# The first scan of a two-layer attention kernel in seven steps a head instead of eight

**Profiler page.** How to read it: one execution, slowest core, us unless ns; L and a number is a source line. 1 busy time by engine, 2 the same in 40 slices (tenths; PEclk the granted TensorE clock), 3 DMA queues, 4 the chain that set the end, 5 groups by cost and what they waited for, 6 DMA issues and landing times. The chain is left out here.

```text
span 5411.8 us, 110188 instructions
## 1 busy us (share of the span) xinstructions
PE 4664.0 (86%) x34502; PEld 2226.5 (41%) x34502; DVE 4333.3 (80%) x23224; ACT 4036.6 (75%) x5196; POOL 1157.8 (21%) x2648
## 2 busy tenths in 40 slices
PE   5788788999798999979888999997999799988776
PEld 2444334353343535334343534444353343534222
DVE  4458888879978897888889788887878988887772
ACT  1457677879687797868769787876879688787763
POOL 2121122222122222212222222222222122121110
PEclk7889899999999999989999999999999899999887
DMA  4322222223123232322313232222223222121110
GB/s 114 76 71 56 60 63 55 71 59 81 50 63 72 52 74 61 77 53 62 74 44 80 57 77 60 68 69 52 71 60 78 54 62 69 41 61 29 34 28 19
DMA packets 356332, 332.20 MB, mean 61 GB/s; under 512 B 102073, under 2 KB 313148, under 8 KB 355710
## 3 DMA queue, kind: packets, MB, share of 16 engines
q1 hardware_dynamic: 355710, 324.84, 24.5%
HBM read 217.54 MB, written 107.13 MB: 60 GB/s over the span
## 5 line engine op out<-in xcount | busy, mean ns | idle before, releaser
L942 DVE MAX8 cand<-s 128x8 f32<-128x67 f32 (+1 forms) x12288 | 1990.2, 223 | 116.5 <-ACT s L894 67.7
L913 ACT ACTIVATE prob<-wide 128x1024 f32<-128x1024 f32 (+1 forms) x1792 | 1779.2, 1025 | 389.2 <-PE wide L635 187.5
L1028 DVE TENSOR_REDUCE part<-score 128x1 f32<-128x512 f32 (+1 forms) x2048 | 1123.1, 564 | 393.4 <-PE score L594 263.5
L681 PE MATMUL att<-prob,v 128*9 128x256 f32 (+1 forms) x14336 | 1104.7, 388 | 27.1 <-ACT prob L913 25.4
L635 PE MATMUL wide<-q,k_att 128*128 128x256 bf16 (+1 forms) x6656 | 1019.8, 280 | 101.0 <-ACT s L894 52.7
L894 ACT ACTIVATE s<-wide 128x1024 f32<-128x1024 f32 (+1 forms) x1024 | 843.3, 845 | 282.7 <-DVEq L1081 149.8
L903 ACT ACTIVATE below<-wide 128x1024 bf16<-128x1024 f32 (+1 forms) x832 | 828.4, 1024 | 127.5 <-PE wide L635 119.6
L594 PE MATMUL score<-k_scan,q 128*128 128x512 bf16 (+1 forms) x2048 | 667.6, 350 | 203.4 <-DVE part L1028 162.7
L635 PEld LDWEIGHTS wide<-q,k_att 128*128 128x128 bf16 (+1 forms) x6656 | 582.4, 100 | 557.6 <-ACT s L894 144.4
L1270 POOL TENSOR_SCALAR flag<-cand,ends 128x24 bf16<-128x24 f32 x512 | 179.4, 350 | 2471.3 <-DVE ends L967 2222.9
L657 PE MATMUL wide<-below,minus_ident 128*128 128x512 bf16 (+1 forms) x1664 | 504.3, 386 | 96.7 <-ACT below L903 85.5
(11 more groups left out here) (161 smaller groups left out, 5166.4 us busy)
## 6 DMA issues: line engine op xcount, KB each, us to landing
k_scan<-k_stack SPq DMA_DIRECT2D x512, 150.1 KB, 2.7
k_stack<-split_b SPq DMA_DIRECT2D x576, 128.0 KB, 2.4
k_att<-k_stack SPq DMA_DIRECT2D x384, 192.0 KB, 3.4
ctxT<-in_ctx_dram SPq DMA_DIRECT2D x32, 800.5 KB, 5.2
q_stack<-split_b SPq DMA_DIRECT2D x192, 64.0 KB, 2.1
q<-q_stack SPq DMA_DIRECT2D x128, 96.0 KB
self_stack<-split_b SPq DMA_DIRECT2D x192, 64.0 KB, 2.1
k_self<-self_stack SPq DMA_DIRECT2D x64, 96.0 KB
```

The lines of the kernel that those rows point to most:

```text
L681: r = tensor.matmul(att[32 * j:32 * j + HD + 1, 0:S], v[0:kc, c, j0 * HG + j, :], m.prob[n % 3][0:kc, j * S:(j + 1) * S], start=(c == 0), ...
L913: scalar.activation(pr[0:kc, :], ps[0:kc, :], ACT.Exp, scale=SCALE).then_inc(sem["wide_done"], 1)
L942: i = vector.max(cand[:, :, c], s[:, KCUT[c]:KCUT[c + 1]])
L1028: vector.tensor_reduce(m.part[:, QT * hh + qt, c:c + 1], score[i % 2][:, 0:wd], AX.X, ALU.max).then_inc(sem["score_max"], 1)
```

**Starting point.**

- time, median of 3 (lowest to highest): 5408.14 us (5399.8 to 5412.83)
- the profiled execution, time and span: 5413.86 us, 5411.8 us
- TensorE products, busy: 4664.0 us (86%)
- VectorE, busy: 4333.3 us (80%)
- ScalarE, busy: 4036.6 us (75%)
- GpSimd, busy: 1157.8 us (21%)
- mean granted clock of TensorE, share of full speed: 0.944

**Computes.**

```python
# first attention
scores = jnp.einsum('bhqd,bhkd->bhqk', q, k) / jnp.sqrt(jnp.float32(D_K))
attn = jax.nn.softmax(scores, axis=-1)
ctx = jnp.einsum('bhqk,bhkd->bhqd', attn, v)
...
# second attention, TOPK = 32
top_scores, top_idx = jax.lax.top_k(scores, eff_k)
w = jax.nn.softmax(top_scores, axis=-1)
```

**Modification.** The first scan has seven steps a head: six of 512 keys, three for each of the two query tiles, and one in which the last 65 keys of both tiles are computed by two products into columns 0 to 64 and 65 to 129 of one bank. One maximum instruction over (2 x 65) writes both tiles' fourth partial maximum. Sixteen of the 128 places of `n0` and of `n0_max` in a period are taken out of the two engines' lists, at positions spread over the period, and the numbers in `LAG` are set to match; the relative order of all other steps is kept. The waits that named step 7 name the last step. The load of the next head's keys (`k_scan`) waits for the last step, as before.

```diff
@@ -25,6 +25,10 @@
 KC = 24
 KCUT = [round(c * NK / KC) for c in range(KC + 1)]
 BANK = 512
+
+BANKS = NK // BANK
+REST = NK - BANKS * BANK
+SCANS = QT * BANKS + 1
 SCALE = float(1.0 / np.sqrt(HD))
 EPS = 1e-5
 NEG = -3.0e38
@@ ORDER and LAG @@
-        cut_add c1 pv.1 n0 c1 pv.1 c1 row_turn.0 c1 s_1 n0 s_1 n0 cut_add n0 cut_add w_k.1 pv.1 s_1*2 pv.1 n0*2
-        cut_add n0 cut_add s_1 pv.1 flag s_1 pv.1 cut_add n0 cut_add n0 c1 pv.1 c1 pv.1 c1 n0 c1 n0 s_1 s_0 n0 cut_add
...
+        cut_add c1 pv.1 n0 c1 pv.1 c1 row_turn.0 c1 s_1 n0 s_1 cut_add n0 cut_add w_k.1 pv.1 s_1*2 pv.1 n0*2 cut_add
+        n0 cut_add s_1 pv.1 flag s_1 pv.1 cut_add n0 cut_add n0 c1 pv.1 c1 pv.1 c1 n0 c1 s_1 s_0 n0 cut_add n0 pv.1
...
     dve="""
-        rank n0_max rank n0_all rank n0_max*2 rank n0_max rank n0_max rank n0_max rank n0_max rank n0_max rank check
-        n0_max rank n0_max rank n0_max rank n0_max rank n0_max rank n0_max rank n0_max rank o_norm.1 n0_max rank check
...
+        rank n0_max rank n0_all rank n0_max*2 rank n0_max rank*2 n0_max rank n0_max rank n0_max rank check n0_max rank
+        n0_max rank n0_max rank n0_max rank*2 n0_max rank n0_max rank o_norm.1 n0_max rank check n0_max least rank
...
 LAG = dict(
     pe={
-        "cut_add": 216, "c1": 244, "pv.1": 217, "n0": 255, "row_turn.0": 9, "s_1": 215, "w_k.1": 9, "flag": 62,
+        "cut_add": 216, "c1": 244, "pv.1": 217, "n0": 223, "row_turn.0": 9, "s_1": 215, "w_k.1": 9, "flag": 62,
...
     dve={
-        "rank": 491, "n0_max": 257, "n0_all": 9, "check": 62, "o_norm.1": 17, "least": 16, "x_add.1": 5,
+        "rank": 491, "n0_max": 225, "n0_all": 9, "check": 62, "o_norm.1": 17, "least": 16, "x_add.1": 5,
...
@@ -120,25 +124,24 @@
         c1_out*2 att_copy.2 exp_0 c1_out row_minus.1 w_k_out.1 exp_0*2 c1_out exp_0*8 c1_out*2 att_copy.0 c1_out cut*2
         exp_1*2 c1_out w_k_out.1 cut*2 exp_1*2 cut*2""",
     dve="""
-        rank n0_max rank n0_all rank n0_max*2 rank n0_max rank n0_max rank n0_max rank n0_max rank n0_max rank check
-        n0_max rank n0_max rank n0_max rank n0_max rank n0_max rank n0_max rank n0_max rank o_norm.1 n0_max rank check
-        n0_max least rank n0_max rank n0_max rank n0_max x_add.1 rank ln_stats.z n0_max ln_aggr.z rank ln_scale.z
-        n0_max rank n0_max rank check n0_max rank n0_max rank n0_max o_norm.0 rank n0_max rank n0_max route_best.z
-        rank n0_max rank x_add.0 n0_max ln_stats.v route_pick.z rank n0_max ln_aggr.v rank check n0_max rank n0_max
-        ln_scale.v rank z_add n0_all rank n0_max*2 rank n0_max rank n0_max route_best.v rank n0_max rank z_add check
-        z_max n0_max route_pick.v z_max rank*4 n0_max z_max rank*2 v_add rank n0_max z_max rank v_add n0_max
-        ln_stats.w check n0_max least n0_max*2 rank n0_max*2 rank ln_aggr.w rank*2 n0_max*2 ln_scale.w rank*2 v_add
-        rank*2 v_add check n0_max*2 o_norm.1 rank n0_max*2 rank*3 n0_max*2 v_add n0_max*2 rank v_add rank n0_max rank
-        n0_max z_max rank check n0_max z_max v_add n0_max v_add x_add.v ln_stats.u z_max ln_aggr.u n0_max rank
-        ln_scale.u rank o_norm.0 z_max n0_max rank*2 o_norm.2 n0_max*2 n0_all n0_max*2 rank*2 n0_max*2 rank n0_max
-        z_max rank*2 n0_max check z_max n0_max rank z_max rank n0_max z_max rank n0_max*2 rank n0_max rank*2 n0_max*2
-        rank n0_max rank check n0_max least rank n0_max rank n0_max rank n0_max rank*2 o_norm.1 n0_max*2 rank o_norm.2
-        rank n0_max rank n0_max check n0_max rank*2 n0_max rank n0_max*2 rank z_max rank*2 n0_max z_max rank*2
-        o_norm.0 n0_max z_max check n0_max rank o_norm.2 z_max n0_max rank n0_max rank n0_max rank n0_all rank
-        n0_max*2 rank n0_max*2 rank n0_max*2 rank n0_max rank check n0_max rank n0_max rank n0_max rank n0_max rank
-        n0_max rank n0_max rank n0_max rank n0_max check rank least n0_max rank o_norm.1 n0_max rank n0_max rank
-        o_norm.2 rank x_add.z n0_max rank n0_max*2 rank n0_max rank check rank*2 n0_max*2 rank n0_max o_norm.0 n0_max
-        rank n0_max rank n0_max rank n0_max rank n0_max rank n0_max check""",
+        rank n0_max rank n0_all rank n0_max*2 rank n0_max rank*2 n0_max rank n0_max rank n0_max rank check n0_max rank
+        n0_max rank n0_max rank n0_max rank*2 n0_max rank n0_max rank o_norm.1 n0_max rank check n0_max least rank
+        n0_max rank n0_max rank n0_max x_add.1 rank ln_stats.z ln_aggr.z rank ln_scale.z n0_max rank n0_max rank check
+        n0_max rank n0_max rank n0_max o_norm.0 rank n0_max rank n0_max route_best.z rank*2 x_add.0 n0_max ln_stats.v
+        route_pick.z rank n0_max ln_aggr.v rank check n0_max rank n0_max ln_scale.v rank z_add n0_all rank n0_max*2
+        rank n0_max rank route_best.v rank n0_max rank z_add check z_max n0_max route_pick.v z_max rank*4 n0_max z_max
+        rank*2 v_add rank n0_max z_max rank v_add n0_max ln_stats.w check n0_max least n0_max rank n0_max*2 rank
+        ln_aggr.w rank*2 n0_max*2 ln_scale.w rank*2 v_add rank*2 v_add check n0_max*2 o_norm.1 rank n0_max rank*3
+        n0_max*2 v_add n0_max*2 rank v_add rank n0_max rank n0_max z_max rank check n0_max z_max v_add*2 x_add.v
+        ln_stats.u z_max ln_aggr.u n0_max rank ln_scale.u rank o_norm.0 z_max n0_max rank*2 o_norm.2 n0_max*2 n0_all
+        n0_max*2 rank*2 n0_max rank n0_max z_max rank*2 n0_max check z_max n0_max rank z_max rank n0_max z_max rank
+        n0_max*2 rank n0_max rank*2 n0_max rank n0_max rank check n0_max least rank n0_max rank n0_max rank n0_max
+        rank*2 o_norm.1 n0_max rank o_norm.2 rank n0_max rank n0_max check n0_max rank*2 n0_max rank n0_max*2 rank
+        z_max rank*2 n0_max z_max rank*2 o_norm.0 z_max check n0_max rank o_norm.2 z_max n0_max rank n0_max rank
+        n0_max rank n0_all rank n0_max*2 rank n0_max rank n0_max*2 rank n0_max rank check n0_max rank n0_max rank
+        n0_max rank n0_max rank*2 n0_max rank n0_max rank n0_max check rank least n0_max rank o_norm.1 n0_max rank
+        n0_max rank o_norm.2 rank x_add.z n0_max rank n0_max rank n0_max rank check rank*2 n0_max*2 rank n0_max
+        o_norm.0 n0_max rank n0_max rank*2 n0_max rank n0_max rank n0_max check""",
     pool="""
         mark shift.0 split.w_k.1 mark*4 shift.1 ln_pow.z mark*2 split.z_qk*2 mark ln_pow.v mark*2 shift.0 split.w_k.0
         mark*2 shift.2 shift.1 ln_pow.w mark*3 split.w_k.0 mark split.w_q ln_pow.u mark shift.2 shift.0 mark
@@ -250,7 +253,7 @@
         for name in ("row_turn", "row_minus", "shift", "rows_out", "rows_in", "u_turn", "o_norm", "att_copy"):
             of(f"{name}.{l}", name, [(l, g) for g in groups])
     for name in ("n0", "n0_max"):
-        of(name, name, [(g, hh, n) for g in groups for hh in range(HG) for n in range(8)])
+        of(name, name, [(g, hh, n) for g in groups for hh in range(HG) for n in range(SCANS)])
     for name in ("c1", "c1_out"):
         of(name, name, [(g, n, c) for g in groups for n in range(QT * HG) for c in range(2)])
     of("rank", "rank", [(n, part) for n in range(QT * HG * NG + 1) for part in range(4)])
@@ -589,11 +592,17 @@
                             q.wait_ge(q_in[0][g % QBUF[0]], 32 * (g // QBUF[0]) + 16)
                         if i >= 2:
                             q.wait_ge(sem["score_max"], i - 1)
-                        qt, c = divmod(n, 4)
-                        a0, wd = c * BANK, min(BANK, NK - c * BANK)
-                        tensor.matmul(score[i % 2][:, 0:wd], m.q[0][g % QBUF[0]][:, hh, qt * P:(qt + 1) * P],
-                                      m.k_scan[0][(HG * g + hh) % 2][:, a0:a0 + wd],
-                                      start=True, stop=True).then_inc(sem["score_full"], 1)
+                        rows, keys = m.q[0][g % QBUF[0]], m.k_scan[0][(HG * g + hh) % 2]
+                        if n < SCANS - 1:
+                            qt, c = divmod(n, BANKS)
+                            r = tensor.matmul(score[i % 2][:, :], rows[:, hh, qt * P:(qt + 1) * P],
+                                              keys[:, c * BANK:(c + 1) * BANK], start=True, stop=True)
+                        else:
+                            for qt in range(QT):
+                                r = tensor.matmul(score[i % 2][:, qt * REST:(qt + 1) * REST],
+                                                  rows[:, hh, qt * P:(qt + 1) * P], keys[:, BANKS * BANK:],
+                                                  start=True, stop=True)
+                        r.then_inc(sem["score_full"], 1)
 
                     elif name == "c1":
                         g, n, c = key
@@ -1019,18 +1028,22 @@
 
                     elif name == "n0_max":
                         g, hh, n = key
-                        qt, c = divmod(n, 4)
                         i = turn("score_out", name, *key)
                         q.wait_ge(sem["score_full"], i + 1)
                         if g and hh == 0 and n == 0:
                             q.wait_ge(sem["n0_ready"], after("n0_all", g - 1))
-                        wd = min(BANK, NK - c * BANK)
```

(43 more changed lines are left out.)

**Forecast.** No engine was taken as full; each runs a fixed order and waits for the others, returning saved time only in part. A third of VectorE's 60 us and of TensorE's 25 us, about 28 us, gave 5380 us, range 5345 to 5412 us.

**After the run.** Run time stayed within half a per cent, down by 0.34%.

The changed kernel took 5395.8 us in the median of ten executions (5383.33 to 5404.38), against 5408.44 us for the kernel before, also of ten. The ratio is 0.9966, 95% interval 0.9954 to 0.9978: 0.34% faster, about 18 us of 5408. One execution of the kernel before, beside the last two experiments, was in a slow state (7693.22 us at a granted clock of 0.706) and is left out. The profiled execution spans 5390.7 us, 21.1 us less than the one before, at a mean granted clock of 0.945 (before 0.944).

A forecast was written before the change was run, and what follows sets the result against it.

The forecast's parts named there:

- VectorE's work: First scan: 512 maxima over 65 keys (109.1 us) become 256 over two rows (72 us), 37 us less, a third gained.
- VectorE's idle time: Ahead of the 65-key maxima: of 46.5 us idle, half as many maxima keep about half, 23 us less, a third gained.
- TensorE waits for a bank: Ahead of the first scan's products: one handshake in eight goes, an eighth of 203 us, 25 us less, a third gained.
- The way to the other side: Seventh step holds its bank longer, delaying the full piece behind; 0.15 us lost per 256 steps gives 5446 us; slower: 0.12.

The follow-up runs named there:

- the last two experiments: The kernel before with the short pieces joined for batches 3 to 16 only (0.9985), and for all 512 heads in the lists of before (0.9946).

**Why the prediction came out where it did.**

The direction and the range were right (5380 us forecast, range 5345 to 5412 us; 5395.8 us measured, ratio 0.9966), but the range also held no gain at all. The gain was forecast at 28 us and came as 18 us (12.6 us between the medians). 20 of the 28 us had been put down to VectorE, which gave nothing, and 8 us to the hand-overs, so that the sum came out near is in part luck: one term too large made up for one too small.

**Main cause, as measured.** The gain comes from joining two short steps of a head into one, so that a PSUM bank is handed between TensorE and VectorE one time less, and not from VectorE's shorter work. With the joined step but two separate maxima in it, so that VectorE was busy for 4329.9 us (before 4333.3 us), the kernel kept the whole gain: 0.9961 of before. With all eight steps and the maxima over the last keys cut to a single key, VectorE was busy for only 4302.1 us and the kernel gained nothing: 1.0003, interval 0.9993 to 1.0013. With the two short pieces of every head joined under the lists of the kernel before it gained as much and more (0.9946), so the positions at which the change cuts the lists aren't the cause either.

**Where it is gained.** At the start, where the first scan has VectorE to itself for the first heads, a head took 5.64 us and now takes 4.84 us: a round of product, semaphore, maximum, semaphore through two banks takes 1.395 us for two steps even if one of them is short, and behind each short maximum VectorE idles for 0.57 or 0.64 us. The ranking of the second attention starts 11.6 us earlier, half of what 0.80 us for each of the 29 heads before it would give, as behind the first heads VectorE also has waits of up to 7 us for a product, before as after. With the joined step in the first two of sixteen batches alone the ranking started just as early (352.8 us against 353.1 us) and the kernel took 0.9985 of before. In the long stretch from the first to the last ranking instruction the change gained 14.0 us in one trace and 18.1 us in a second one.

**Step: VectorE's work, 37 us less, a third of it on the path.** This is the step that failed. The sum of durations was forecast well (72 us for the joined maxima, 73.0 us measured; 281 ns each, 285 ns measured), but no gain from it can be seen where a third was forecast: 31 us less busy time, by maxima over one key, gave 0 us, at most 4 by the interval, and two separate maxima in the joined step took nothing away. It was also no 37 us of the engine's time: VectorE's whole busy time fell by 18 us only (4333.3 to 4315.2 us), as the records of neighbouring instructions overlap. The page "VectorE: DVE Perf Modes" of the Trainium skill, section "The TRN2 errata — SBUF-src ops pay a fixed extra latency per instruction", says of instructions that read SBUF that many small tiles each pay a latency which one large tile pays once. The maxima here read PSUM, and their durations go the same way (285 ns for one, 213 ns for each of two); the runs show that the saving was off the path.

**Step: VectorE's idle time, 23 us less, since half as many short maxima have half the idle time ahead.** This failed too: 46.5 us became 42.6 us. 32.7 us of the 46.5 stood behind the branch of the second attention's check. That pause falls on whichever instruction comes next in the list, and doesn't go away with one of them: ahead of all the first scan's maxima together it was 124.4 us and is 120.2 us. Idle time of VectorE that ends with one such maximum was no part of the maximum's cost.

**Step: TensorE waits for a bank, an eighth of 203 us = 25 us less, a third of it on the path.** The mechanism was the right one and both sizes were off. The idle time ahead of these products fell by 16.5 us (203.4 to 186.9 us), not by 25, and next to a measured gain of 18 us more than a third of it was probably on the path, which is inferred from the sizes alone. An eighth of all 203 us was too much because most of it has nothing to do with the number of steps: 35.6 us were waits for keys from memory, and 80.8 us four waits while VectorE ranked whole rows of 1601 scores again, and neither was shorter with seven steps (40.5 and 80.9 us). The even share of an eighth also missed where the cost lies: at the start it isn't one eighth but one seventh of a head's time (0.80 of 5.64 us) that a short step costs.

**The way to the other side**, a new seventh step that holds its bank longer and makes the full piece behind it late by 0.15 us, didn't occur: at the start the gap ahead of that piece is 0.57 us, as it was before behind a single short maximum, and from 1000 to 4800 us TensorE waited for a joined maximum only four times, 43.1 us, of which 42.6 us are two of those long waits. The 0.15 us had no row behind it.

What stays open is how much of the gain in the long stretch is the hand-over and how much TensorE's shorter work. TensorE's waits for these maxima are shorter there by 13 us (103.5 to 90.3 us from 1000 to 4800 us), which fits the gain of 14.0 us. But joining also puts the two short products back to back, and TensorE, the fullest engine, was busy 5 us less in the stretch (4325.3 to 4320.4 us). No run put the products back to back and kept both hand-overs. At the start this hardly counts, as a product begins there only when a maximum has freed its bank. With batches 3 to 16 alone joined the kernel took 0.9985 of before.

**What to carry to other kernels.**

Where two engines pass two buffers back and forth and wait for each other, count the rounds before the work: here a step of 65 keys cost 0.80 us of a head of 5.64 us, no less than a full one (half of 1.395 us), and cutting its instruction shorter gave nothing. Put short remainders together so that one hand-over carries them; whether one instruction or two then worked on them made no difference that showed. A saving in busy time on an engine at 80% is no estimate of the gain: look for the idle time behind the step that goes, and ask whether that idle time belongs to the step or only happens to stand ahead of it. Before a share of a wait is taken, split the sum: four single waits made 80.8 of the 103.5 us here, and the change could touch only the rest.

**What the runs showed of the hardware that was not expected.**

- The records of two VectorE instructions back to back overlap. Two maxima over 65 keys, 216 ns each in the mean, took 0.35 us together, not 0.43 us. Sums of durations overstate such an engine's work: with 256 maxima fewer, 36 us less in one group was 18 us less in its busy time, while shorter maxima of the same number took away nearly their full sum (31 of 33 us).
- The same VectorE instruction doesn't always take the same time. The ranking's maxima over 67 values had a median of 222 ns in the trace of before, 224 ns in five later ones and 220 ns in the last two, a spread of 1.8%, while the kernel before took 5412.07 and 5411.0 us beside the last six of these. So a difference of some ns between single traces says nothing about a change.
